# Two attentions of a four-stage chain: probabilities scaled on GpSimd in place of a transposed spread of reciprocals, with a new written-out order

## The chip, the core and the metric

The kernel runs on one core of one Trainium2 chip. The metric is the device time of one execution in microseconds (us); lower is better. The five engines are called by the names of the profile: PE (TensorE matmuls), PEld (TensorE weight loads), DVE (VectorE), ACT (ScalarE), POOL (GpSimd), and SP, which here only issues transfers.

## What is computed

Four cross-attention blocks run after each other on 32 sequences of 64 x 256, all in float32. The last block has two attentions of 16 heads with 16 columns each, then an MLP:

```
def attention(q, k, v, mask):
    scores = einsum('bhqd,bhkd->bhqk', q, k) / sqrt(HD)
    scores = scores * mask - 10000.0 * (1.0 - mask)
    probs = softmax(scores, axis=-1)
    return einsum('bhqk,bhkd->bhqd', probs, v)

ln_out = layernorm(hidden_states, ln1_s, ln1_b)
q, k, v = split(ln_out @ w_qkv + b_qkv, 3, axis=-1)
x = hidden_states + merge_heads(attention(q, k, v, ltor_mask)) @ w_ao + b_ao
ln_out = layernorm(x, ln2_s, ln2_b)
q, (k, v) = ln_out @ w_q + b_q, split(encoder_states @ w_kv + b_kv, 2, axis=-1)
x = x + merge_heads(attention(q, k, v, cross_mask)) @ w_co + b_co
x = x + gelu(layernorm(x, ln3_s, ln3_b) @ w1 + b1) @ w2 + b2
```

The blocks before it are an attention of 8 heads with 256 x 256 scores for each sequence (the largest part of the work), an attention of 16 heads, and one of 16 heads over the keys of two sources followed by an MLP.

## The kernel before, in words

The sequences are worked on in 16 pairs, counted from 0 to 15. For each pair the work is cut into stages with one letter each: `n`, `q`, `a`, `d` are the first block (norm, queries, scores with their softmax, and transposes with the product with the values), `k` makes keys and values from the context for three later attentions, `b` is the second block, `e` and `g` the third (attention and MLP), and `c`, `f` and `h` the last (self attention, cross attention, MLP). A pair passes through a/d, b, e, g, c, f and h one after the other. Each engine has a program for each stage and pair, cut into steps by `yield`.

What order the steps of different stages and pairs have on an engine is written out in the table `ORDER`: one string for each engine, a letter for each step, and `weave` follows it. `BANK` says in the same manner which of the seven PSUM banks each result goes to. Every engine runs its steps strictly in that order; between engines there are semaphores. The first block runs up to four pairs ahead (`AHEAD`), so that PE always has large pieces to fill waits with. At the end of the string for PE only the stages of the last pairs are left. There the letter `w` puts small matmuls (L1255) that compute nothing that is used; `IDLE_WORK` says how many there are behind the 32 of the start, and they wait until the first block of the last pair is done.

An attention of the stages b, e, c and f works on a pair thus (`pe_attention`, `dve_attention`, `act_attention`, and the helpers of POOL):

- PE writes the scores of all heads (L684) into four banks. DVE scales them into `T.p` (L1219 for f, L1170 for c), for c and f POOL adds the mask (L824), and DVE takes the maximum and subtracts it (L754, L759). All this is in two halves, r = 0 and 1, of 8 heads each, 128 x 512 elements.
- ACT takes the exponential in place (L788). DVE sums it (L763) and takes the reciprocal (L766).
- PE transposes the probabilities, four 128 x 128 blocks for a half (L698); ACT copies the result back over `T.p` (L795). PE multiplies it with the values (L711), the fill named "o".
- The probabilities of c, e and f are not divided by their sum before that. POOL spreads the reciprocals over the columns of their heads into `T.wide` (`pool_wide`, L835, two copies of 128 x 128), PE transposes these two blocks into the free half of the same bank (L716), ACT copies the product out (L799), and DVE multiplies it with the transposed reciprocals (L771).
- Stage b has the other form already: `pool_scale` (L844) multiplies each half of the probabilities with its reciprocals before they are transposed, and nothing has to be done to the product.
- PE projects the result (L725), the fill named "p", and DVE adds the residual (L781). The norm of the next stage follows (DVE, with one power of POOL, L886).

The places that the text speaks of:

```
            if not T in (B,):
                pe.wait_ge(T.s["wide"], T.at(i, "wide", KT))
                for f in range(KT):
                    last = pe.transpose(ps[:, D + f * P:D + (f + 1) * P], T.wide[:, f, :], ident[:, :])
```

Of the kernel before, what the change touches and what calls it, by code (L numbers as in the profile page):

```python
# [63 lines left out]
IDLE_WORK = 68  # L64
# [18 lines left out]
def transpose_fills():  # L83
    fills = []
    for u, j, n in units():
# [24 lines left out]
        "nkbsssbnssssfnssskndsnfbedndnkednnebknybfdnneefkfnenekydybbnbnekfkfdydnnkbynefnkbddnynenkfdykdffeybnbnednnkdfn"  # L110
        "ybkyfnbennbeefbkydnfkfeydyyyy"),
    "pe": (
        "wwwwwwwwwwwwwwwwwwwwwwswwwknwsnkswwwwwwqqnasnaakkkskdkddadndddaaddsdnsddaaddddqddqaadddkkdkddnanadbkdbddbndddd"
        "adadddbbabdndbaekeeddeeddqddddqaddekebeenanaedbebaddkgdkggndddggbbaabdcdbncecedccdddaadedecdcdcecdqqddfaddfdfd"
        "eeeenanbefbfdefdkkfkaagkkgddgkhgngbdddkhhckhhcccbbacbdddnbaddeaacececdddcedeqddfddddfqfddeeeebnaanefbfefdkdkka"
        "agfkgdggngdddbadhdcdkhndkcchccbkbabddcbkehecaaceddcddeheddqfddddfqfddeebeenanefafefbkfkkaagkkkggnddgghbdhkkhdc"
        "hnhcbccbddcabddddbaddeaaddeecdcdececqqddfddddfdfdeeeebanenafefbaafgkgdfgkkggnhkkdhbddkhckkcccddcadbhdbddabddcn"
        "hbddceaaceecddeeddfdddfdqfddeebeeanqebffaafedkfkkangkkgbdggngdhdkhhcbnhcccbhcddbaaddbkdkecdcddaacedecddededddf"
        "dddfqfddqneeeeaneffafbekfkkbdaagdkgggdgdkkbddhnkckhchchchacdbbdddnbaddcbcdeaaceeddcdeeddqfdddfdafddqneebeednae"
        "fbfefdkkagfdgkgkdknggbddaahkkhchndddbccdbcbddcadbkhhcedcaaceedcededddfdddfqfddqeeeennaefbfefbkfkkaaakkgkgdgdgh"  # L120
        "dnghbdkkchnccchddcabbddbddbhcceaddaacdededcededdfdddfdqfddqeeeenaeffnfebkkkaagbkfnkggdbdgkdgdhkaddchbckcbhchha"
        "cbddddbaddnccaaeddecdedeceqddfdddfdfddqnebeeeanaefbfefdkkfkagkkngbdkggnhgadhcdkccbchbcddbaadhchdbcddekddaacdee"
        "ddcdeeddfddddfdfqqdeeebenanaebffedfdkkfgaakgghndkggbdkhcnhckkcbcbddcaabdhbdhedkcdcddaacdedecddeeddfdddfdqfddee"
        "beeaqnebffefanaagkfgkdgdkgkghbddknkkhchcnccbddbcaabdhbhdedcdkcddaacedddedceeddqqdfdddfddfebenneebefafefkkfkaaa"
        "kdgkgdgdhggkhbdkchcccddcaabhhdbkcddcdbcbddecaaedfedfdfdeeddddddfffkkddkeebkbefebwwekhehhgkbbgbgbgegeeewwweckcc"
        "chkcweeewehwecwwecwwwcwwgcggfggfwwfwwwcwwwccwwwfccfwwwfkfcwwcwwwcwwwwchwwwhfwwwfwwfhhhffwwwwfwwwwfwwwwwwwwwwwh"
        "wwwhhhh"),
# [12 lines left out]
    "dve": (  # L140
        "nnsknkknnknnnsnnnsnasansaaskaksfaaakndanadnanaaandnsdaanasnananankddaaabkaakakddaaadnaaannanakdadbbbbbabbdbbab"
        "bdbannneaananaabadbnnaaeendaneaeeeeeddaeadekeaenaannaneaaegbgggbbbgdbbkbkabbdangnbbgbagnacccakcndabnbcanacadec"
        "cnakeccccaaccecnccadcdaacnecfeffaeefeeadfdaffefeefdnfeffaffeffafeagfdgkgngfhahgaahnhknagagkdnabgncccbnbebcbnbb"
        "hhkbbkabbbfchcacccadcncadaabccacacnccacneennacakdacffdfeeaefeekedfdeffeffdefefnaafffaefffaaegngkfggdbgannaaakf"
        "gagahnhhgdachnnccbbbcbnbabdfabnbhdbcbcbkabhncceccnccaacccbccanecakanckadkeackaffdaffeeeeedehfdeffdfeefefnfafff"
        "efffakengfagaggfaghhaakanangfangkhdbenhgabcnbbbbnbcckhcbhbbbnbnabhdncccccakacckddcabancaccaaadeccecaadnaceecff"
        "feaefebeddfeffdfefefeafknfafefaaegffggfgangaafagnkfahegnhhahagcnfcknchbbabdbbcbkbhbckbcdbbccbcakcadcncdnccckan"
        "aahcnnbckncnaaadceaaeacfdfafeefeeedfedffedfefefafeffnfaefffbaaaefagkgagfghhgankeaangbabhbnbgbbhbbngnbcccncnbhd"
        "bbdahckcncchccccaacncbnaaadnckcdacncakaeckafaaedcfaffdefeeeedfedffeffeefnffefnkfffdfaeakfaaeggfageghgaafahagdg"
        "hbnankgdcckahcbbbbncbnbbbnbkhahbcncbbhacccacdccdcancaacbccnacnananckeaeadcafdkffaeefeeeedfdaaffffedeanefffekff"  # L150
        "ffefaaegggfgnagdankfhaghghnedbkhgabbbcnbcbcbbcabnkbnabnbhbaanhacddacccnccaccnabcncchkccnacfkadaeceaakcafdffaee"
        "feeedfedfffefeefdffkeffnffenfaakefgaggngfaahgakabahnkghhgaannanndgcccbhbfcdbbknahbcbbcbkbnebbbcccacnccdccabcdc"
        "cncaaahnaaacedaaeakcfdfkfaeefeeedfedffefefefeffffnffdfaenkaegggfggaananknafbaghghbabbbbhbbnkhgcddcacbcbbfbaaeb"
        "kakhchcnnhaccccadcdccacabnacccacanadnbnenkaaecdakcfffeeaefeeefddffeffdefenffaaenffaefffaeagfgggknfgahnaakhhngb"
        "abbbbbnhgnknnbbdfngcccbcahebbdccabcchccnaccacnccccahcdbndaaakkakaaceaeaadcfffdbaefeeeedfefdffefdeeffneafaffafe"
        "kffaaeggggfngkfanahahdhngahgnkaangnabccbcnbbcbbdbbbbnhbbcchkecnfccacacaacdbccaccdnnkcncaahacbeaaeacdffdfkaefee"
        "eedfedffedffeefafeffffeffakegnggagafagnaakafhkhhggdaaahkngbcncbcbnnnbnbbcbbbdfbaehbccnkhbccnacccaccbaancdccabd"
        "cnhcknaaakeaacdeadckfffaeeeeefeeddfedfffefeeffefkfffeffkanafnegfahggaagegkahaahgahdgagccafchbcbdbbbhbcbcbbbkcc"
        "ccaabcabcccacackcdhcdkabacbcffafakfeaaeafdkffdafffeffeffeffefdedekedefekeefehbhbbhbbhebbegggbgbbgbbhgehgkbgcec"
        "cefceeeeececeeccececececcccecccegggggccfffhgfggcfccfcffffcffcfffffcccccfccccccfchhhcfhkcfffffhffffhfffffffhfff"  # L160
        "hhhhhhh"),
# [99 lines left out]
def build(nc, dram, out):  # L261
    ctx = ExitStack()
    with ctx:
# [405 lines left out]
        def pe_attention(T, i, values, dst_free):  # L669
# [900 lines left out]
```

## Time and profile before

| | us |
|---|---|
| median of three runs (lowest, highest) | 1190.07 (1185.77, 1190.25) |
| the profiled execution | 1190.05 |
| its span, first to last instruction | 1188.3 |
| PE busy (share of the span) | 1177.5 (99%) |
| DVE busy | 943.5 (79%) |
| ACT busy | 843.8 (71%) |
| POOL busy | 636.4 (54%) |

The times of engines overlap and do not add up. A matmul's end is modelled, so that the distance from one start to the next says more of PE's pace than a duration. Float32 matmuls appear as two records each, transposes as one.

### The profile page before, as it was taken

How to read it: one execution, taken by the hardware profiler on the slowest of the kernel's cores; microseconds unless marked ns; L12 is line 12 of the kernel's file. 1: busy time of each engine (PE TensorE's matmuls, PEld its weight loads, DVE VectorE, ACT ScalarE, POOL GpSimd, SP SyncE). 2: the span in 40 equal slices, each digit the busy share in tenths (PEclk: the TensorE clock that was granted, in tenths of full speed). 3: DMA queues.
4: the chain of work that ended last, by engine and by line, in shares of the span. 5: the costliest groups of instructions: out<-in, count | busy, mean ns of one | idle time of the engine just before them, and what ended most of it. 6: DMA issues, size and time to landing. Idle time of an engine off the chain costs nothing.

```text
span 1188.3 us, 35233 instructions
## 1 busy us (share of the span) xinstructions
PE 1177.5 (99%) x13192; PEld 973.2 (82%) x13192; DVE 943.5 (79%) x2282; ACT 843.8 (71%) x2273; POOL 636.4 (54%) x1003
## 2 busy tenths in 40 slices
PE   9999999999999999999999999999999999999998
PEld 8777788887887879888787887878888787888887
DVE  4788787978878787787969788797887979788764
ACT  3777786776777677687777868677686776866543
POOL 1654664646465464645656466464654555373341
PEclk8999999999999999999999999999999999999999
DMA  7400000000100000010000000010000100000000
GB/s 240 153 19 29 2 26 12 28 3 7 30 7 20 18 20 14 7 31 7 26 1 11 27 17 25 1 34 6 8 21 1 28 16 2 13 6 2 1 6 10
DMA packets 27623, 27.90 MB, mean 23 GB/s; under 512 B 11073, under 2 KB 25409, under 8 KB 26817
## 3 DMA queue, kind: packets, MB, share of 16 engines
q1 hardware_dynamic: 26240, 24.99, 6.9%
q8 instruction: 109, 1.79, 0.6%
q10 hardware_dynamic: 1216, 0.66, 0.3%
q14 instruction: 58, 0.47, 0.1%
HBM read 23.53 MB, written 2.10 MB: 22 GB/s over the span
## 4 chain that ended last, share of the span: by engine, by line
PE 95%; DVE 2%; ACT 1%; issue 1%; POOL 0%; POOLq 0%; ACTq 0%; DVEq 0%
PE bank L540 10%; PE bank L660 10%; PE attended L615 10%; PE bank L952 10%; PE bank L600 10%; PE bank L962 9%; PE bank L698 6%; PE bank L666 6%; PE bank L725 5%; PE bank L684 4%; PE bank L711 4%; PE bank L511 3%; PE bank L653 3%; PE bank L434 2%; PE attended L1255 2%; PE bank L716 1%
## 5 line engine op out<-in xcount | busy, mean ns | idle before, releaser
L587 POOL TENSOR_SCALAR p_a<-p_a,rec_a 128x256 f32<-128x256 f32 x512 | 246.0, 495 | 121.3 <-DVE rec_a L561 117.9
L576 ACT ACTIVATE p_a<-bank,nmax_a 128x256 f32<-128x256 f32 x512 | 237.3, 475 | 48.8 <-DVE nmax_a L555 47.8
L555 DVE TENSOR_REDUCE nmax_a<-bank 128x2 f32<-128x512 f32 x256 | 170.4, 679 | 15.3 <-PE bank L540 14.0
L600 PE MATMUL bank<-ident,p_a 128*128 128x128 f32 x1024 | 143.0, 275 | 0.3 <-POOL p_a L587 0.2
L540 PE MATMUL bank<-cc,q_a 64*128 64x256 f32 x1024 | 133.0, 390 | 0.4
L600 PEld LDWEIGHTS bank<-ident,p_a 128*128 128x128 f32 x1024 | 116.2, 142 | 17.2 <-issue 10.8
L615 PE MATMUL attended<-p_a,v_a 128*64 128x256 f32 x1024 | 125.8, 386 | 0.2 <-DVE p_a L633 0.2
L540 PEld LDWEIGHTS bank<-cc,q_a 64*128 64x128 f32 x1024 | 93.6, 186 | 24.6 <-issue 12.9
L576 ACT ACTIVATION_READ_ACCUMULATOR p_a<-bank,nmax_a 128x1 f32 x512 | 105.6, 206 | 0.0
L615 PEld LDWEIGHTS attended<-p_a,v_a 128*64 128x64 f32 x1024 | 67.2, 136 | 43.5 <-issue 14.6
L633 DVE COPY p_a<-bank 128x512 f32<-128x512 f32 x128 | 86.3, 679 | 7.3 <-PE bank L600 6.8
L648 ACT ACTIVATE p_a<-bank 128x512 f32<-128x512 f32 x128 | 75.7, 599 | 20.9 <-PE bank L600 20.2
L952 PE MATMUL bank<-h_xnT,wc 128*128 128x128 f32 x512 | 62.2, 276 | 0.5 <-ACT h_xnT L907 0.5
L952 PE MATMUL bank<-g_xnT,wb 128*128 128x128 f32 x512 | 61.7, 276 | 0.0
L952 PEld LDWEIGHTS bank<-h_xnT,wc 128*128 128x128 f32 x512 | 59.9, 192 | 1.7 <-ACT h_xnT L907 1.2
L952 PEld LDWEIGHTS bank<-g_xnT,wb 128*128 128x128 f32 x512 | 59.7, 192 | 0.8 <-ACT g_xnT L907 0.2
L962 PE MATMUL bank<-wc,h_hid 128*128 128x256 f32 x256 | 59.8, 380 | 0.0
L962 PE MATMUL bank<-wb,g_hid 128*128 128x256 f32 x256 | 59.7, 381 | 0.0
L523 ACT ACTIVATE q_a<-bank,bq 128x512 f32<-128x512 f32 x64 | 42.3, 686 | 24.0 <-PE bank L511 23.8
L844 POOL TENSOR_TENSOR b_p<-b_p,b_rec 128x512 f32<-128x512 f32 x32 | 33.6, 1053 | 46.3 <-DVE b_rec L766 46.3
L1136 POOL TENSOR_TENSOR e_p<-e_p,e_max 128x1024 f32<-128x1024 f32 x26 | 49.2, 1901 | 13.4 <-DVE e_max L754 13.3
L824 POOL TENSOR_TENSOR c_p<-c_p,self_add 128x512 f32<-128x512 f32 x32 | 41.8, 1311 | 20.0 <-DVE c_p L1170 19.9
(262 smaller groups left out, 2893.5 us busy)
## 6 DMA issues: line engine op xcount, KB each, us to landing
xx<-in_x SPq DMA_DIRECT2D x32, 128.0 KB, 2.8
cc<-in_ctx SPq DMA_DIRECT2D x32, 128.0 KB, 2.7
wc<-in_wc SPq DMA_DIRECT2D x3, 1024.0 KB, 12.1
k_c<-in_ctx SPq DMA_DIRECT2D x16, 128.0 KB, 2.3
wb<-in_wb SPq DMA_DIRECT2D x2, 1024.0 KB, 6.2
res_a<-in_x SPq DMA_DIRECT2D x16, 128.0 KB, 2.4
out<-y_out SPq DMA_DIRECT2D x16, 128.0 KB
wb<-in_wb SPq DMA_DIRECT2D x2, 512.0 KB, 4.9
```

Of the source, the lines that this page charges most:

```text
L540: ins = mm(bs[e][:, qt * D:(qt + 1) * D], q_a[rows_, j, n, qt * P:(qt + 1) * P], cc[rows_, z, n, :], start=True, stop=True)
L555: dve.tensor_reduce(nmax_a[:, n, e, :], ps[:, :].rearrange("p (q k) -> p q k", q=KT), AX.X, ALU.max, negate=True).then_inc(A.s["max"], 1)
L576: last = act.activation(p_a[:, j % 2, n, e, qt, :], ps[:, qt * D:(qt + 1) * D], ACT.Exp, bias=nmax_a[:, n, e, qt:qt + 1], accum_out=sum_a[ ...
L587: last = pool.tensor_scalar(p_a[:, j % 2, n, e, qt, :], p_a[:, j % 2, n, e, qt, :], rec_a[:, n, e, qt:qt + 1], 1.0, ALU.mult, ALU.mult)
L600: last = nc.tensor.transpose(ps[:, kt * D + qt * P:kt * D + (qt + 1) * P], p_a[:, j % 2, n, e, qt, kt * P:(kt + 1) * P], ident[:, :])
L615: last = mm(attended_bank[n * S:(n + 1) * S, 0:D], v_a[:, n, kt, h * S:(h + 1) * S], p_a[:, j % 2, n, e, kt, :], start=h == 0 and kt == 0, ...
L633: release(A, dve.tensor_copy(p_a[:, j % 2, n, 1, :, :], ps[:, :].rearrange("p (k q) -> p k q", k=KT)), i, ("x", u, 1))
L648: release(A, act.activation(p_a[:, j % 2, n, 0, :, :], ps[:, :].rearrange("p (k q) -> p k q", k=KT), ACT.Copy), i, ("x", u, 0))
L660: last = mm(ps[:, m * P:(m + 1) * P], w[:, k, m * P:(m + 1) * P], srcT[:, k, :], start=k == 0, stop=k == KT - 1)
L666: last = mm(ps[:, 0:D], srcT[:, k, :], w[:, k, :], start=k == 0, stop=k == KT - 1)
L952: last = mm(ps[:, m * P:(m + 1) * P], W["w1"][:, k, cols_], T.xnT[:, k, :], start=k == 0, stop=k == KT - 1)
L962: last = mm(ps[:, 0:D], T.hid[:, m, :], W["w2"][:, m, :], start=m == 0, stop=m == MT - 1)
```

## The change

Stages c and f take the form of stage b. Where the code asked for `T in (B,)` it now asks for `T in (B, C, F)`, and POOL runs `pool_scale` in place of `pool_wide` for both; e keeps the old form.

```
@@ pe_attention @@
-                    if T in (B,):
+                    if T in (B, C, F):
                         pe.wait_ge(T.s["scaled"], T.at(i, "scaled", r + 1))
                     else:
                         pe.wait_ge(T.s["exp"], T.at(i, "exp", r + 1))
...
-            if not T in (B,):
+            if not T in (B, C, F):
                 pe.wait_ge(T.s["wide"], T.at(i, "wide", KT))
                 for f in range(KT):
                     last = pe.transpose(ps[:, D + f * P:D + (f + 1) * P], T.wide[:, f, :], ident[:, :])
@@ dve_attention @@
-            if not T in (B,):
+            if not T in (B, C, F):
                 yield
                 dve.wait_ge(T.s["att"], T.at(i, "att", 1))
                 ps = wait_fill(T, dve, i, "o")
@@ act_attention @@
-                    if not T in (B,):
+                    if not T in (B, C, F):
                         act.wait_ge(T.s["sum"], T.at(i, "sum", r + 1))
...
-            if T in (B,):
+            if T in (B, C, F):
                 release(T, ins, i, "o")
@@ pool_c, pool_f @@
-            yield from pool_wide(C, i)
+            yield from pool_scale(C, i)
-            yield from pool_wide(F, i)
+            yield from pool_scale(F, i)
@@ tables @@
-IDLE_WORK = 68
+IDLE_WORK = 84
```

The strings of `ORDER` for all five engines and the string `BANK` are new. The counts of steps stay the same, but for 32 steps of DVE that are gone (the multiply of c and f in each pair) and 16 `w` more on PE. Lines of the new kernel stand one lower, as `BANK` is a line shorter.

On PE, the last f attention of the program (pair 15), from its scores (L684, then L683) to its projection (L725, then L724); `attended<-mean_of_all` are the matmuls of `w`. Before:

```order
L684 MATMUL bank<-f_kblk,f_qT 64x128 x16
L952 MATMUL bank<-h_xnT,wc 128x128 x8
L962 MATMUL bank<-wc,h_hid 128x256 x8
L698 MATMUL bank<-ident,f_p 128x128 x8
L1255 MATMUL attended<-mean_of_all 128x128 x4
L711 MATMUL bank<-f_p,f_v 32x64 x16
L716 MATMUL bank<-ident,f_qT 128x128 x2
L1255 MATMUL attended<-mean_of_all 128x128 x4
L725 MATMUL bank<-wc,f_yT 128x256 x2
```

and now:

```order
L683 MATMUL bank<-f_kblk,f_qT 64x128 x16
L951 MATMUL bank<-h_xnT,wc 128x128 x8
L961 MATMUL bank<-wc,h_hid 128x256 x8
L1254 MATMUL attended<-mean_of_all 128x128 x8
L697 MATMUL bank<-ident,f_p 128x128 x4
L1254 MATMUL attended<-mean_of_all 128x128
L697 MATMUL bank<-ident,f_p 128x128 x4
L1254 MATMUL attended<-mean_of_all 128x128 x2
L710 MATMUL bank<-f_p,f_v 32x64 x16
L1254 MATMUL attended<-mean_of_all 128x128
L724 MATMUL bank<-wc,f_yT 128x256 x2
```

The two transposes of the spread reciprocals are gone, and eight more matmuls of `w` stand ahead of the transposes of the probabilities, which now come in two pieces.

On POOL, the f attention of pair 14 and the c attention of pair 15, from the added mask of the one to the reciprocals of the other. Before:

```order
L824 TENSOR_TENSOR f_p<-f_p,m_add 128x512 x2
L815 TENSOR_TENSOR c_kblk<-c_kT,row_mask 128x512
L835 COPY f_qT<-f_rec 128x128 x2
L824 TENSOR_TENSOR c_p<-c_p,self_add 128x512 x2
L835 COPY c_qT<-c_rec 128x128 x2
```

and now:

```order
L823 TENSOR_TENSOR f_p<-f_p,m_add 128x512 x2
L814 TENSOR_TENSOR f_kblk<-f_kT,row_mask 128x512
L814 TENSOR_TENSOR c_kblk<-c_kT,row_mask 128x512
L843 TENSOR_TENSOR f_p<-f_p,f_rec 128x512 x2
L823 TENSOR_TENSOR c_p<-c_p,self_add 128x512 x2
L843 TENSOR_TENSOR c_p<-c_p,c_rec 128x512 x2
```

The two scalings stand where the two copies stood, ahead of the mask of c.

On PE, the f attention of a pair in the middle (pair 7), from its scores to the transposes of its first half. Before:

```order
L684 MATMUL bank<-f_kblk,f_qT 64x128 x16
L615 MATMUL attended<-p_a,v_a 64x256 x8
L511 MATMUL bank<-xx,wm 128x512 x2
L698 MATMUL bank<-ident,e_p 128x128 x16
L434 MATMUL bank<-wvo,cc 128x256 x8
L540 MATMUL bank<-cc,q_a 128x256 x4
L711 MATMUL bank<-e_p,e_v 32x64 x32
L716 MATMUL bank<-ident,e_qT 128x128 x2
L698 MATMUL bank<-ident,f_p 128x128 x4
```

and now:

```order
L683 MATMUL bank<-f_kblk,f_qT 64x128 x16
L614 MATMUL attended<-p_a,v_a 64x256 x8
L697 MATMUL bank<-ident,e_p 128x128 x16
L652 MATMUL bank<-ident,x 128x128 x2
L433 MATMUL bank<-wvo,cc 128x256 x4
L510 MATMUL bank<-xx,wm 128x512 x2
L433 MATMUL bank<-wvo,cc 128x256 x4
L539 MATMUL bank<-cc,q_a 128x256 x4
L710 MATMUL bank<-e_p,e_v 32x64 x32
L715 MATMUL bank<-ident,e_qT 128x128 x2
L659 MATMUL bank<-b_xT,wb 128x128 x4
L697 MATMUL bank<-ident,f_p 128x128 x4
```

Two transposes and one projection of stage b have moved in between the scores and the transposes of their probabilities.

## Rows read from the trace of the kernel before

**Rows 1.** The page, part 1: busy time of each engine, share, instructions.

```profile
PE 1177.5 (99%) x13192; PEld 973.2 (82%) x13192; DVE 943.5 (79%) x2282; ACT 843.8 (71%) x2273; POOL 636.4 (54%) x1003
```

**Rows 2.** Stretches: length, busy time of each engine, granted clock, DMA share, GB/s.

```profile
60.00:1050.00 990.00, 988.59 (x11217) 815.09 (x11214) 813.66 (x1967) 739.33 (x2009) 558.09 (x867) 1.00 0.06 15
...
1079.50:1188.30 108.80, 102.65 (x1150) 89.23 (x1148) 70.27 (x163) 52.40 (x103) 33.36 (x46) 1.00 0.02 5
```

**Rows 3.** Groups of PE: count | busy us, mean ns | idle before, releaser.

```profile
L600 PE MATMUL bank<-ident,p_a 128*128 128x128 f32 x1024 | 143.0, 275 | 0.3 <-POOL p_a L587 0.2
...
L698 PE MATMUL bank<-ident,b_p 128*128 128x128 f32 x128 | 18.7, 275 | 0.1
...
L716 PE MATMUL bank<-ident,f_qT 128*128 128x128 f32 x32 | 7.0, 301 | 0.0
...
L716 PE MATMUL bank<-ident,c_qT 128*128 128x128 f32 x32 | 7.0, 300 | 0.0
```

**Rows 4.** Timeline of PE, an f attention in the middle: start us, us, work.

```profile
659.40 0.44 PE L716 MATMUL bank<-ident,f_qT 128*128 128x128 f32 x2
659.67 1.06 PE L660 MATMUL bank<-b_xT,wb 128*128 128x128 f32 x8
```

**Rows 5.** Groups of POOL, same columns as rows 3.

```profile
L587 POOL TENSOR_SCALAR p_a<-p_a,rec_a 128x256 f32<-128x256 f32 x512 | 246.0, 495 | 121.3 <-DVE rec_a L561 117.9 <-ACT c_p L795 3.1
...
L844 POOL TENSOR_TENSOR b_p<-b_p,b_rec 128x512 f32<-128x512 f32 x32 | 33.6, 1053 | 46.3 <-DVE b_rec L766 46.3
...
L835 POOL COPY f_qT<-f_rec 128x128 f32<-128x128 f32 x32 | 8.6, 294 | 24.4 <-DVE f_rec L766 24.3
L835 POOL COPY c_qT<-c_rec 128x128 f32<-128x128 f32 x32 | 8.6, 296 | 32.1 <-DVE c_rec L766 32.1
```

**Rows 6.** Groups of DVE, same columns as rows 3.

```profile
L1170 DVE TENSOR_TENSOR c_p<-bank,self_mul 128x256 f32<-128x256 f32 x64 | 23.9, 416 | 22.4 <-PE bank L684 22.2
...
L771 DVE TENSOR_TENSOR c_yT<-c_yT,bank 128x256 f32<-128x256 f32 x16 | 6.7, 417 | 3.9 <-ACT c_yT L799 3.8
...
L939 DVE TENSOR_TENSOR f_kT<-bank,cols 128x256 f32<-128x256 f32 x16 | 6.6, 415 | 3.9 <-PE bank L660 3.9
```

**Rows 7.** Timeline of PE, last f attention and what precedes it (1160 to 1174).

```profile
1160.29 0.38 PE L653 MATMUL bank<-ident,f_yT 128*128 128x128 f32 x2
...
1169.31 1.36 PE L698 MATMUL bank<-ident,f_p 128*128 128x128 f32 x8
1170.51 1.06 PE L1255 MATMUL attended<-mean_of_all 128*128 128x128 f32 x8
1171.49 0.65 PE L711 MATMUL bank<-f_p,f_v 128*32 128x64 f32 x32
1172.08 0.44 PE L716 MATMUL bank<-ident,f_qT 128*128 128x128 f32 x2
1172.35 1.06 PE L1255 MATMUL attended<-mean_of_all 128*128 128x128 f32 x8
1173.45 1.13 PE L725 MATMUL bank<-wc,f_yT 128*128 128x256 f32 x4
```

**Rows 8.** Timeline of DVE, last f attention.

```profile
1159.36 0.41 DVE L879 TENSOR_SCALAR f_yT<-x,f_mv,f_rstd 128x256 f32<-128x256 f32 x1 [0.68 <-POOL f_rstd L886]
...
1169.29 0.69 DVE L763 TENSOR_REDUCE f_sum<-f_p 128x8 f32<-128x512 f32 x1
1170.01 0.20 DVE L766 RECIPROCAL f_rec<-f_sum 128x8 f32<-128x8 f32 x1
1170.13 0.63 DVE L763 TENSOR_REDUCE f_sum<-f_p 128x8 f32<-128x512 f32 x1
...
1172.97 0.42 DVE L771 TENSOR_TENSOR f_yT<-f_yT,bank 128x256 f32<-128x256 f32 x1 [1.76 <-ACT f_yT L799]
```

**Rows 9.** Timeline of ACT, last f attention.

```profile
1170.06 1.33 ACT L795 ACTIVATE f_p<-bank 128x512 f32<-128x512 f32 x2
```

**Rows 10.** One line's instructions on DVE: count, ns min/median/max, first and last start.

```profile
L759 DVE TENSOR_TENSOR c_p<-c_p,c_max x32: 642/692/1301, 136.3 to 1151.3; 128x512 f32<-128x512 f32 x32
```

More of the change, by code:

```diff
@@ L63 @@
 WARM_UP = 32
-IDLE_WORK = 68
+IDLE_WORK = 84
 SHIFTED_APART = 13
@@ new lines @@
+    "pool": (
+        "ssknaaaaanaaaaakaakkaaaakaaaaaaaabbaakaaeaaneaaeeeaaeaaggababkccnaaaacacacecceaaaffaegekffeeaffakaaghhkaccaaab"
+        "bkcccnaaaeccgaeafafaaeeffkeeaffakghaakhccaaabbckacacngaceaaceffaaaaeeffeekffkaghaahkacaacanacbbccakaceacaeaaff"
+        "aaeekffeegffaagakhhaakaccbcnbkaaccaaccaeaaefafaaeegffekeffkagaaahahkccabbacanckcacacaeagaaeffaaeekffeeffkagaha"
+        "kahccaaabcakbccnaaccaeaeaffaagaeekffeeffakaaaghhkcacaaabbancakcceaccaaaeffgaaeeffkkeeffaghhkaaaaaccbcbkaaccnac"
+        "acaeaaeaffgaaeeffeeffkakgaaahkhacckbacbaaccaeanccaaeaagffaaeefkfeeffkgaaakhahcabcbncaaccaccagkaaeaaeaffaaeefke"
+        "efakffaghhaakccbacabncaaccackgaaaaeeffaaaeeffeeffkgkaahhkaccaabcbncacaaccaaekgaaaefafaakffeeffkagaaahaakhccbca"
+        "bcccacaakeaaffaaegffaakkffkhehegbbekcecccgceeccgffccffkcffcccchhffffffhh"),
@@ new lines @@
+    "25412360125340156235435624350621436423540215643021530643650426136153601536042531620453205432054136205431523106"
+    "31054254256346546342150634502153416504316503421036241620153453654235046315043621504315602431562045341354210426"
+    "34102514025614014251302651024365214036521405120531642064506423056142301526431052643105264105326326432164312052"
+    "02640360103542103541026531042310246132045613213213024103251643265134256103546120342510324056235621352615362534"
+    "25310265431402034625301453260145632012124152415402164352164305261452361405261304520456210362130450465206425402"
@@ L190, in fill_places @@
+    "03425160136014356012453016530124653012340615240361245362450316240531234056134561345613452613452631452631456314"
+    "5623405621435602143560")
 def fill_places():
@@ L712, in pe_attention @@
                                           T.pt[:, r, c, 2 * g + f, b * S:(b + 1) * S], start=c == 0, stop=c == blocks - 1)
-            if not T in (B,):
+            if not T in (B, C, F):
                 pe.wait_ge(T.s["wide"], T.at(i, "wide", KT))
@@ L766, in dve_attention @@
                 dve.reciprocal(T.rec[:, r, :], T.sum[:, r, :]).then_inc(T.s["rec"], 1)
-            if not T in (B,):
+            if not T in (B, C, F):
                 yield
@@ L791, in act_attention @@
                     yield
-                    if not T in (B,):
+                    if not T in (B, C, F):
                         act.wait_ge(T.s["sum"], T.at(i, "sum", r + 1))
@@ L1182, in pool_c @@
             yield from pool_attention(C, i, self_add, lambda pool: ready(pool, i))
-            yield from pool_wide(C, i)
+            yield from pool_scale(C, i)
         def pe_f(i):
@@ L1238, in pool_f @@
             yield from pool_attention(F, i, m4_add, lambda pool: pool.wait_ge(F.s["mask"], F.at(i, "mask", 2)))
-            yield from pool_wide(F, i)
+            yield from pool_scale(F, i)
         def pool_h(i):
```

133 lines of the change are left out of this document (59 added, 74 removed).

## The prediction

> **What bounds the kernel now.** The busy times come first: PE 99%, DVE 79%, ACT 71%, POOL 54% of the span [rows 1]. A busy PE is partly a matter of modelled ends, so the stretches come next. From 60 to 1050 us PE is busy for 988.6 of 990 us at a granted clock of 1.00, that is 2.4 GHz, while POOL works 558 us, 56% [rows 2]. In that stretch PE alone sets the pace: less PE work is less time, as long as what feeds PE arrives. From 1079.5 on the first block is over. PE is again shown as nearly full (102.7 of 108.8 us), but part of that are the matmuls of `w`, and DVE, ACT and POOL have 65%, 48% and 31% to do [rows 2]. There the chain of one pair through e, g, c, f and h sets the time. So the change has to be priced twice: as PE work in the long part, as latency at the end.
>
> **The long part: what PE loses.** 64 transposes of spread reciprocals go, in 32 steps, two stages by 16 pairs [rows 3]. Their busy time is 7.0 + 7.0 = 14.0 us, but that counts the overlapping end of each. The distance of starts is what PE gets back: in a middle pair the step starts at 659.40 and the next work at 659.67 [rows 4], in the last one at 1172.08 and 1172.35 [rows 7]. That is 0.27 us a step, 0.135 a transpose; I take it, for the busy time would need PE to do nothing else meanwhile. 28 of the 32 steps lie ahead of the end, where I reckon c and f of pairs 14 and 15 by themselves: 28 x 0.27 = 7.6 us. Both bounds for all 32: 8.6 by starts, 14.0 by busy time.
>
> The Trainium skill (TensorE: Matmul & The Clock Gate, Part 4: PE-mode transpose) says that a transpose of this size takes about 275 ns in a kernel's context. The mean duration here agrees (300 ns), the distance of starts does not (135 ns); by the page's figure taken as cost, an estimate, the sum below would be about 8 us lower, near 1178.
>
> **What POOL and DVE get.** POOL gains 64 multiplies of 128 x 512 and loses 64 copies: 64 x (1.053 - 0.295) = 48.5 us [rows 5], 636 to 685 us, 58% of the span. That lies beside PE: in the long part POOL has 44% idle. DVE loses 32 multiplies of 0.417 us, 13 us [rows 6], which were off the path of PE and bring nothing there. ACT's copies lose a wait for the sum, which the new wait for the scaling covers; nothing.
>
> What is new in the long part is a longer chain from scores to transposes: they waited for the exponential and now wait for sum, reciprocal and scaling. Stage b has that form already, and PE sat idle for 0.1 us in all before its 128 transposes [rows 3]. The new order also leaves more room: in pair 7 two transposes and a projection of stage b stand between. I cost this at zero; its bounds are 0.1 us in all (stage b) and one whole scaling for each of the pairs, which is a rival below.
>
> **The end: what the chain pays.** The last f attention shows it. The second sum ends at 1170.13 + 0.63 = 1170.76 [rows 8]; the second copy of the transposed probabilities at 1170.06 + 1.33 = 1171.39 [rows 9], and the product starts at 1171.49 [rows 7]. In the new form the first reciprocal (1170.01 + 0.20 = 1170.21) [rows 8] starts a scaling of 1.05, the second follows at once: 2 x 1.05 = 2.1, to 1172.3. The second four transposes take about 0.65 (half of 1.36) [rows 7], their copy 0.65 (half of 1.33) [rows 9]: the product starts at about 1173.7, 2.2 us later. Behind it the way is shorter. Product to projection was 1173.45 - 1171.49 = 1.96 [rows 7]; of that fall away the transposes (0.27) and the multiply with its handshakes (1173.45 - 1172.97 = 0.48) [rows 7, 8]. Net 2.2 - 0.75 = **1.4 us** for an attention that nothing covers.
>
> - f of pair 15: +1.4, nothing beside it.
> - c of pair 15: +1.4, but the norm of f then waited already: its result was there at 1159.36 + 0.41 = 1159.77 [rows 8], its transposes came at 1160.29 [rows 7], behind half of an MLP. That 0.5 absorbs part: +0.9. The scalings of f (pair 14) that stand ahead of c's mask on POOL are about made up for by f's multiply (0.42) that leaves DVE's queue.
> - c of pair 14 lies beside e and g of pair 15. In the new order of DVE a third piece of c's scores stands ahead of e's first sum (0.4), and one bias of keys (0.4) ahead of g's norm [rows 6]: +0.8. f of pair 14 is covered by c of pair 15.
>
> Together +3.1 us. Its bounds: 0, if the chain has slack that I don't see, and 4 x 1.4 + 0.8 = 6.4 if nothing covers the two earlier ones.
>
> **Idle work.** 16 more `w`. Four of them took 1171.49 - 1170.51 = 0.98 us [rows 7], 0.245 each: 3.9 us. They stand where PE would wait, so I don't add them; they are a second reading of the same waits: 8.6 - 3.9 = 4.7 us gain.
>
> **Sum.** 1190.05 - 7.6 + 3.1 = **1185.5 us**, against the profiled execution, whose time lies 0.02 under the median of the runs. That is 0.4% less. About 0.5%, 6 us, is what a measurement of this kernel can tell from no change, so the likeliest case is just short of that, and its own range is 1182 to 1189.
>
> **Rivals.**
>
> *The end costs nothing.* If the waits at the end are there anyway and the longer chains fit in, all 32 steps count: 1190.05 - 8.6 = 1181.4. For it: DVE, ACT and POOL are less than two thirds busy there [rows 2]. Against: nothing stands between f of pair 15 and the output but its own chain. Chance 0.25.
>
> *Slower: POOL's queue holds up the first block.* POOL works in order. Its largest task is scaling the probabilities of the first block, 512 pieces of 0.495 us [rows 5], and PE waits for these next. A scaling of c or f that waits for its reciprocal holds all pieces behind it. POOL idles 121 us before those pieces, nearly all of it waiting for DVE [rows 5], so it has no stock of them in hand. If each pair holds PE for one scaling, 16 x 1.05 = 16.8: 1202. It decides from 4.5 / 14 = 0.32 us for each of the 14 pairs before the end; past that the kernel gets slower. Against it: PE waited 0.2 us in all for these pieces, with the 32 scalings of b in the same queue [rows 3, 5]. Chance 0.10.
>
> *No change: POOL and DVE get in each other's way.* DVE's subtraction of the maximum reads two tiles; its median is 0.69 us, but its longest instance took 1.30 [rows 10], 0.61 more. 64 more POOL multiplies of two tiles, each holding up one such DVE instruction, are 39 us more on DVE, to 970 us or 82%: no bound. If one in eight of these reaches PE, it is 64 / 8 x 0.61 = 4.9, and the time is 1190.4. The Trainium skill (SBUF — State Buffer, section "SBUF: two separate sides") states that VectorE and GpSimd lock a shared port pair for a whole instruction, a VectorE operation with two SBUF inputs included; the longest instance fits that. Against it: the median is near the minimum, so it is rare. Chance 0.15.
>
> **How the numbers follow.** Forecast 0.50, rivals 0.25, 0.10, 0.15. Faster by over 0.5% means below 1184.1: most of the first rival (0.22) and three tenths of the forecast (0.15), 0.37. Slower by over 0.5% means above 1196: the slower rival (0.09) and a rest for a far worse meeting of POOL and DVE (0.02), 0.11. Within: 0.52. The range takes in the cheap end and the third rival, 1180 to 1190.5, and leaves out the slower one and a little below.
>
> **What would show it.** Right: the group of L715 holds only e's 32 transposes; POOL's busy time near 685 us; PE idle before the transposes of c and f (L697) together below 2 us ahead of the last d; PE's long part shorter by about 7 us; the last f attention from its transposes' start to its projection longer than the old 4.1 us [rows 7]. Wrong: PE idle before the first block's transposes released by POOL (the queue rival), a mean of DVE's subtraction well over 0.8 us (the port rival), a granted clock below 1.00 in the last 110 us, or an end as short as before.

## The result and the profile after

The changed kernel takes 1196.04 us, median of five runs, against 1190.15 for the kernel before beside it: ratio over all runs 1.0076, interval 1.0058 to 1.0094 (of the two medians alone 1.0049). It is **slower by 0.8%** by that ratio, where 1185.5 was forecast; the range ended at 1190.5, and this side had a chance of 0.11. The profiled execution took 1198.49, with a span of 1196.7.

The times of one kernel can lie some 4 us apart, since the first 60 us of an execution last that much longer when the clock granted in them is 0.94 and not 1.00, and of the changed kernel's five runs two took 1195.8 and 1196.0 at a mean granted clock of 0.997, where the profiled one took 1198.49 at 0.996. So stretches of the profiled executions are compared from here on, and not whole times alone.

What page and stretches of the changed kernel show, to be laid beside [rows 1, 2] (same columns):

```profile
PE 1179.2 (99%) x13160; PEld 970.7 (81%) x13160; DVE 936.7 (78%) x2250; ACT 846.4 (71%) x2275; POOL 687.2 (57%) x1003
```

```profile
60.00:1050.00 990.00, 986.18 (x11192) 808.18 (x11193) 808.54 (x1940) 741.34 (x2006) 599.91 (x866) 1.00 0.06 17
...
1076.10:1196.70 120.60, 110.03 (x1220) 96.22 (x1218) 72.36 (x162) 55.53 (x111) 40.16 (x47) 0.99 0.02 5
```

Engine by engine the change did what it says: POOL has 51 us more, DVE 7 us less, PE 32 transposes fewer in each of two groups and 16 idle matmuls more. PE is still busy for 986 of 990 us. But in these 990 us it finished no more work than before, as a point shows that both programs must pass with the same work behind them: the scores of f of pair 13. In the kernel before,

```profile
1065.75 0.70 PE L684 MATMUL bank<-f_kblk,f_qT 32*64 32x128 f32 x32 [0.17 <-DVE f_qT L928]
```

and in the changed one,

```profile
1065.81 0.70 PE L683 MATMUL bank<-f_kblk,f_qT 32*64 32x128 f32 x32 [0.17 <-DVE f_qT L927]
```

the same microsecond, with 27 of the 32 removed steps already saved. This dividing point is used for all runs. "Long part" is from the first block's last product of pair 1 to the scores of f of pair 13, "end" from there to PE's last step.

| us | long part | end |
|---|---|---|
| before | 969.16 | 118.10 |
| after | 969.44 | 126.42 |

The spans differ by 8.4: -0.2 ahead of the long part, 0.3 in the long part, where -7.6 was forecast, and **8.3 at the end**, where +3.1 was.

At the end two views stand out. First PE, some 8 us behind the dividing point, in the changed kernel:

```profile
1074.25 1.95 PE L614 MATMUL attended<-p_a,v_a 128*64 128x256 f32 x16 [0.77 <-ACT p_a L647]
1076.13 1.09 PE L697 MATMUL bank<-ident,f_p 128*128 128x128 f32 x8
1080.42 0.71 PE L1254 MATMUL attended<-mean_of_all 128*128 128x128 f32 x4 [3.20 <-DVE x L640]
1081.06 0.83 PE L710 MATMUL bank<-f_p,f_v 128*32 128x64 f32 x32
1081.96 2.07 PE L665 MATMUL bank<-wc,k_cT 128*128 128x256 f32 x4
```

The first idle matmuls (`w`, L1254) wait 3.20 us for DVE's `x`, with ready work behind them: they write the bank `attended`, from which that `x` (the first block's output for pair 15) is still to be read. DVE comes to it late, behind the third attention's maxima:

```profile
1076.06 1.20 DVE L753 TENSOR_REDUCE e_max<-e_p 128x8 f32<-128x1024 f32 x1
...
1078.76 1.21 DVE L753 TENSOR_REDUCE e_max<-e_p 128x8 f32<-128x1024 f32 x1
1079.89 0.47 DVE L640 SCALAR_TENSOR_TENSOR x<-attended,out_bias,res_a 128x256 f32<-128x256 f32 x1
```

But it was no earlier in the kernel before, and stood behind the same operations. What has moved is `w` on PE, which there came more than 5 us after `x`:

```profile
1078.59 1.21 DVE L754 TENSOR_REDUCE e_max<-e_p 128x8 f32<-128x1024 f32 x1
1079.71 0.47 DVE L641 SCALAR_TENSOR_TENSOR x<-attended,out_bias,res_a 128x256 f32<-128x256 f32 x1
...
1085.38 0.71 PE L1255 MATMUL attended<-mean_of_all 128*128 128x128 f32 x4
```

Second the last f attention, to be read beside [rows 7]:

```profile
1170.14 0.70 PE L683 MATMUL bank<-f_kblk,f_qT 32*64 32x128 f32 x32
...
1176.11 1.95 PE L1254 MATMUL attended<-mean_of_all 128*128 128x128 f32 x16
1178.28 0.66 PE L697 MATMUL bank<-ident,f_p 128*128 128x128 f32 x4 [0.23 <-POOL f_p L843]
...
1179.29 0.66 PE L697 MATMUL bank<-ident,f_p 128*128 128x128 f32 x4
...
1180.67 0.65 PE L710 MATMUL bank<-f_p,f_v 128*32 128x64 f32 x32 [0.29 <-issue]
...
1181.82 1.13 PE L724 MATMUL bank<-wc,f_yT 128*128 128x256 f32 x4
```

From its scores to its projection it takes 11.68 us. Before it took 10.21, from these scores to the projection at 1173.45:

```profile
1163.24 0.70 PE L684 MATMUL bank<-f_kblk,f_qT 32*64 32x128 f32 x32
```

The transposes now follow POOL's scaling, which waits for the reciprocals:

```profile
1177.19 2.04 POOL L843 TENSOR_TENSOR f_p<-f_p,f_rec 128x512 f32<-128x512 f32 x2 [2.90 <-DVE f_rec L765]
```

The same distance for the others at the end: c of pair 15 11.83 (before 10.06), f of pair 14 12.73 (11.75), c of pair 14 13.20 (12.78).

### How the long part is split

A busy PE hides what it waits for, so the long part (1230 steps of PE in every version) was split. Each step is given the usual distance from its start to the next one's: the median, over the traces, for its kind and for the tile shapes (128 x 128, 64 x 128, ...) of the steps ahead of it and behind it. The sum is "work"; what is left of the elapsed time is "waits". The last column counts the steps that begin with another tile shape than the step ahead of them. The split is worked out, not shown by a view: good to about a microsecond for the kernels before and after, to a few for orders that lie far from both.

| | elapsed | work | waits | changes of tile shape |
|---|---|---|---|---|
| before | 969.2 | 964.5 | 4.6 | 391 |
| after | 969.4 | 960.3 | 9.1 | 402 |

The experiments below carry the same split.

### The profile page after: what moved, and what is told of

Same layout as the page of the kernel before. It is cut to its first block, busy times and chain, and to the rows that moved or that the text cites. A ratio compares the mean times of both kernels' runs of the same rounds, so it can differ in the third digit from the quotient of the medians.

```text
span 1196.7 us, 34988 instructions
## 1 busy us (share of the span) xinstructions
PE 1179.2 (99%) x13160; PEld 970.7 (81%) x13160; DVE 936.7 (78%) x2250; ACT 846.4 (71%) x2275; POOL 687.2 (57%) x1003
## 4 chain that ended last, share of the span: by engine, by line
PE 94%; DVE 3%; POOL 1%; issue 1%; ACT 1%; POOLq 0%; DVEq 0%
PE bank L659 11%; PE bank L539 11%; PE attended L614 10%; PE bank L599 10%; PE bank L951 10%; PE bank L961 9%; PE bank L665 6%; PE bank L697 6%; PE bank L724 4%; PE bank L683 4%; PE bank L710 4%; PE bank L652 3%; PE bank L510 3%; PE bank L433 2%; PE attended L1254 1%
## 5 line engine op out<-in xcount | busy, mean ns | idle before, releaser
L586 POOL TENSOR_SCALAR p_a<-p_a,rec_a 128x256 f32<-128x256 f32 x512 | 248.1, 503 | 112.8 <-DVE rec_a L560 112.6
L599 PEld LDWEIGHTS bank<-ident,p_a 128*128 128x128 f32 x1024 | 115.6, 142 | 21.5 <-issue 10.7
```

The costliest lines, as they stand in the source:

```text
L586: last = pool.tensor_scalar(p_a[:, j % 2, n, e, qt, :], p_a[:, j % 2, n, e, qt, :], rec_a[:, n, e, qt:qt + 1], 1.0, ALU.mult, ALU.mult)
L599: last = nc.tensor.transpose(ps[:, kt * D + qt * P:kt * D + (qt + 1) * P], p_a[:, j % 2, n, e, qt, kt * P:(kt + 1) * P], ident[:, :])
```

## The experiments

Each was timed beside the kernel before, which took between 1186 and 1191 us. Edits are against the changed kernel unless said otherwise; in the strings a letter is one step.

### The end: the first idle matmuls

`e1_w_later` moves two letters in PE's string, so that the first `w` stand behind ready work:

```
-"...ddddddddffwwfkkkfeebkbeebkehkehh..."
+"...ddddddddfffkkkfeebkbeebkwwehkehh..."
```

> The changed kernel with two matmul groups of idle work moved on PE: the first `w w`, which stood ahead of the transposes of f of pair 13's product, now stand behind b15.S and k15.v1. Theory A (the first `w` waits 3.2 us for DVE's x1 step of pair 15, since it writes the bank that x1 reads, and the half granted clock behind that wait costs about 1.7 us more): the 3.2 us idle row at `w` is gone, the granted clock of 1080 to 1085 us rises from 0.66 to about 1.00, and the time is about 1191 us, 5 below the changed kernel. Theory B (the end is long because of the longer chains of c and f alone, and the wait at `w` only takes the place of another wait): some other PE row at 1080 takes over the idle time, and the time stays at 1195 to 1197 us. In both the stretch from 60 us to the last piece of the first block's work does not change (within 1 us).

`e4_x1_first` leaves PE alone and brings DVE's `x` of pair 15 forward:

```
-"...dfeeeekedeefkheeheh..."
+"...dfeedeekeeefkheeheh..."
```

> The changed kernel with one DVE step moved: x1 of pair 15 now stands ahead of the maxima of e of pair 14 (directly behind its masks) and no longer behind them; PE's order is untouched, the first `w w` stand where they stood. Theory A (the first `w` waits for x1 only because x1 stands late on DVE): the wait at `w` falls from 3.2 us to under 0.8, and the time is about 1191.5 us. e of pair 14 is then 0.5 us later, which should not show. Theory B (the chains alone): no change, 1195 to 1197 us.

Measured: e1 1194.6, ratio 1.0046 [1.0026, 1.0066], end 122.4, **-4.0**. e4 1191.54, 1.0027 [1.0013, 1.0041], end 123.1, -3.3. The long part stays (969.4, 969.3). In e4 `x` comes before the idle matmuls want it, and they wait for nothing:

```profile
1072.88 0.48 DVE L640 SCALAR_TENSOR_TENSOR x<-attended,out_bias,res_a 128x256 f32<-128x256 f32 x1
...
1073.69 0.61 PE L1254 MATMUL attended<-mean_of_all 128*128 128x128 f32 x4
```

Two unlike edits that end the same wait give nearly the same gain: some four of the 8.3 us are that wait. The sizes are those of one profiled execution each; by whole times e4 lies clear of the changed kernel's interval, and e1's interval overlaps it.

Some of it is clock. In the changed kernel the stretch behind the 3.20 us of idle runs at a granted clock of 0.66, between the levels of 1.2 and 2.4 GHz, and the four matmuls of L665 above take 2.07 us, in e1 1.13. In e1 PE is idle for 0.79 us at this place (a copy of ACT), is full in the stretch that follows, and the clock stays at 1.00. So some 2.4 of the 4.0 are idle time and the rest the slower clock, an estimate. The stretch 1080 to 1085 of the changed kernel, then of e1:

```profile
1080.00:1085.00 5.00, 4.52 (x46) 3.65 (x47) 2.71 (x3) 2.22 (x6) 0.00 (x0) 0.66 0.00 0
```

```profile
1080.00:1085.00 5.00, 5.00 (x41) 4.61 (x40) 4.55 (x9) 4.61 (x13) 0.69 (x1) 1.00 0.00 0
```

### The end: idle matmuls, scalings, and the old order

`e7_fewer_w` is e1 without the 16 added `w` (8 ahead of the scores of c of pair 15, 8 ahead of the transposes of f of pair 15; `IDLE_WORK` 84 to 68).

> The kernel of e1_w_later without 16 of its idle matmuls: the eight ahead of the scores of c of pair 15 and the eight ahead of the transposes of f of pair 15 (68 are left, as many as before). Theory (idle work only fills waits, as the prediction took it): the time stays within 1 us of e1_w_later (1194.6), and PE stands idle about 2 us at each of the two places; if the granted clock falls there, 1 to 2 us longer. Rival (the idle matmuls stand on the path): 3 to 4 us shorter, 1191.

Measured: 1192.57, 1.0047 [1.0029, 1.0065]; end 122.4, as in e1. The added idle matmuls only fill waits.

`e3_one_head` is e1 with the scalings of c and f made short, which leaves seven of eight heads unscaled (the ends of lines are left out here):

```
-v = heads_of(T, r)
-pool.tensor_tensor(v, v, bc(bc(T.rec[:, r, :], 2, S), 1, T.blocks), ALU.mult)...
+n = HB if T is B else 1
+v = heads_of(T, r)[:, :, 0:n, :]
+pool.tensor_tensor(v, v, bc(bc(T.rec[:, r, 0:n], 2, S), 1, T.blocks), ALU.mult)...
```

> The kernel of e1_w_later in which POOL scales only one head of eight in each half of c and f (the other seven heads' probabilities are left unscaled: that part of the computation is left out). The order, the waits and the number of instructions stay; a scaling is 128 x 64 and costs POOL some 0.2 to 0.3 us in place of 1.05, so POOL has about 48 us less to do. Theory C1 (POOL's load brings the small waits of the long part): they vanish, the long part is 7 us shorter, and with the shorter scalings at the end the time is 1182 to 1185 us. Theory D (the order brings them): the long part keeps its length, only the end is shorter by the 4 to 6 us of scaling on its path: 1186 to 1188 us.

Measured: 1187.9, 1.0003 [0.9989, 1.0018]. Against e1 the long part is 1.0 shorter (968.4), the end 2.0 (120.4). So POOL's time for the scalings is 3 us of the whole. In the long part 0.8 of the 1.0 is one wait, behind c of pair 1, as PE shows it in the changed kernel:

```profile
214.46 1.13 PE L724 MATMUL bank<-wc,c_yT 128*128 128x256 f32 x4
...
216.43 1.20 PE L683 MATMUL bank<-e_kblk,e_qT 32*64 32x128 f32 x64 [0.84 <-DVE p_a L632]
```

and in e3:

```profile
210.75 1.13 PE L724 MATMUL bank<-wc,c_yT 128*128 128x256 f32 x4
211.95 1.20 PE L683 MATMUL bank<-e_kblk,e_qT 32*64 32x128 f32 x64
```

`e13_old_end` takes the changed kernel's strings up to the dividing point and the strings and form of the kernel before from there: c of pairs 14 and 15 and f of 13 to 15 spread their reciprocals, `IDLE_WORK` is 68. `scaling` is true for b, for c of pairs 0 to 13 and for f of pairs 0 to 12:

```
-if T in (B, C, F):
+if scaling(T, i):
```

> The changed kernel up to the scores of f of pair 13 (form and order: c of pairs 0 to 13 and f of 0 to 12 in the new form), from there on the kernel before: old form for the last c and f, old order, 68 idle matmuls. Ahead of that point both kernels have the same work behind them, and both traces reach it at 1065.0 us. Theory (the long part of the change wins nothing in sum, and all of the loss lies in the end): 1190 us, within 1.5 us of the kernel before. Rival (the long part leaves the queues of DVE, ACT and POOL later than PE's own time shows, and the end is long for that reason): 1193 to 1197. Rival (the long part does win some 3 us, as its last product of the first block shows): 1186 to 1187.

Measured: 1190.67, 1.0013 [0.9998, 1.0027]: the time of the kernel before. Long part 969.5, end 118.5. **All of the loss lies behind the dividing point**, and the changed long part is worth nothing.

### The long part: form and order apart

`e2_order_alone` keeps the changed order with the old form (on e1's strings):

```
-if T in (B, C, F):
+if T in (B,):
...
-yield from pool_scale(C, i)
+yield from pool_wide(C, i)
```

(the same for F), with the 32 letters of DVE's multiply put back, and six letters of POOL's string one to four places elsewhere. PE, ACT and SP keep theirs.

> The kernel of e1_w_later with the old form of c and f put back: their reciprocals are spread and transposed, DVE multiplies, POOL copies; all other steps keep the new order. So it is the new order without the new form. Theory C (the small waits of PE ahead of the first block's work, about 7.7 us in the long part, come from the scalings, by POOL's load or by the longer chain from scores to transposes): they vanish here, PE has its 7 us of transposes back, the long part is as long as in the changed kernel and the end is about 3 us shorter than in e1_w_later: about 1188 to 1189 us. Theory D (the new order itself brings them): they stay, the long part is 7 us longer than in the changed kernel, and the time is 1195 to 1198 us.

`e6_old_order` is the converse: the order of the kernel before, with the new form for c up to pair 13 and f up to pair 12. Only steps of c and f move, by 1 to 4 us: 81 of PE's 1447 steps other than `w`, where the change moves 434.

> The new form in the order of the kernel before: c has the new form in pairs 0 to 13 and f in pairs 0 to 12, 27 steps; the last c and f keep the old form, and the whole end keeps its old order and its 68 idle matmuls. Of the order, only what has to wait for the scalings is moved: transposes of probabilities, product and projection of c and f about 1 to 4 us later on PE, their copies on ACT (81 of 1447 PE steps change their place, where the changed kernel moved 434). Theory D (the long part of the changed kernel gained nothing because its new order costs what the form gives): here the form's gain stays, 27 x 0.27 = 7.3 us, 1183 us, at most 1.5 us of it lost at the moved steps: 1182 to 1185. Theory C (the longer chain through POOL eats the gain whatever the order): waits of PE in front of the transposes of c and f, 1188 to 1192 us.

| us | total | ratio | long part | work | waits | end |
|---|---|---|---|---|---|---|
| e2 | 1208.51 | 1.0152 [1.0128, 1.0176] | 980.5 | 968.0 | 12.5 | 125.7 |
| e6 | 1231.03 | 1.037 [1.035, 1.039] | 1013.5 | 962.5 | 51.0 | 118.1 |

Both went past what either theory expected of them (at most 1198 for e2, 1192 for e6). Read e2 against the changed kernel: in the same order the form saves 7.7 us of PE's work (968.0 to 960.3) and 3.4 of waits. Read it against the kernel before: the new order with the old form costs 11.3, as 3.5 of work and 7.9 of waits. Of these waits, PE's idle rows in e2 put 2.0 us down to the old form's multiply (L771), where it was put back; so 11.3 is not the price of the order alone. Read e6 against the kernel before: in the old order the form costs 44. Its waits name the place. Waits of PE from 60 to 1106 (what waited and for what: us in total, times, longest):

```profile
PE bank L703 <- POOL f_p L849: 7.1, 16, 0.9
PE bank L703 <- POOL c_p L849: 5.1, 9, 1.1
PE bank L716 <- issue: 4.5, 6, 1.5
```

(L703, L849 and L716 are the transposes, the scaling and the product with the values in that kernel.) PE waits 12.2 us for the scalings themselves; how the rest of the 51 divides is not shown, nor is what the 81 moved steps cost by themselves. So the longer chain is real; the new order is what hides it, and the order is not free.

### Is there an order that keeps the gain?

Eight further orders, with no other edit than in the strings, were made by the same rules for either form: steps moved past steps of other chains, so that less should wait. The old form began from the order before, the new form from e1's; "mixed" is new form with the old end, from the order of e6 in e10, of e13 in e15. (The expectations count changes of tile up to the first block's last product of pair 15: 398 before.) The first set (e8 to e10) moved some 300 of PE's steps, the second (e11, e12) some 250, the third (e14 to e16) some 160.

> The kernel before with nothing changed but the order: steps of PE, DVE, ACT and POOL moved by up to some ten places past steps of other chains, so as to take out the small waits of PE; the old form in all pairs, 68 idle matmuls. Theory O (the order of the four queues decides as much as the form): faster than before without any change of form, 1180 to 1187 us. Rival (the old order is as good as it gets, PE has 988.6 of 990 us of work in the long part): 1189 to 1193.

> The kernel of e1_w_later with its steps moved in the same manner (the new form in all pairs, 84 idle matmuls). Theory O: faster than the changed kernel by about as much as e8 is faster than before, plus the wait at the first idle matmul: 1183 to 1189, no better than e8. Rival F (in an order that suits it, the new form is ahead by what it takes from PE, 7 to 8 us less the chain at the end): 4 us or more under e8.

> The kernel of e6 (new form for c of pairs 0 to 13 and f of 0 to 12, old form and old idle work at the end) with its steps moved in the same manner. Theory O: the 12 us that PE waited for scalings of c and f in e6, and most of what followed from them, go; 1182 to 1189. Theory C (the chain through POOL eats the gain whatever the order): it stays above 1200 us.

> A second attempt at e8: the kernel before, old form in all pairs, 68 idle matmuls, with only the order of PE, DVE, ACT and POOL changed. This time an order was sought that has room: no more loads of ACT's function tables than before (64; e8 had 96, of 1.28 us each), and results ready some 0.1 us ahead of their use. Theory O (the order of the queues is worth more than the form): 1180 to 1187 us, with PE idle before the first block's work near zero. Rival (such shifts cost more than they bring, as in e8): over 1192.

> The same for e1_w_later: the new form in all pairs, 84 idle matmuls, order sought by the same rules (62 table loads). Theory O: within 5 us of e11 and at least 5 us under the changed kernel's 1196, 1182 to 1190. Rival F (the form is worth its 7 to 8 us of PE work once its order suits it): 4 us or more under e11. Rival (order of the changed kernel already suits its form): 1192 to 1197.

> The kernel before, old form in all pairs, only the order of PE, DVE, ACT and POOL changed; other than in e11, steps of one tile shape were kept together on PE (411 changes of tile in the long part; e11 had 473, before 398). Theory S (in e11 it was the changes of tile that cost the 20 us): the long part is again about as long as before, 982 us from the first block's last product of pair 1 to that of pair 15, within 4 us, and the time 1185 to 1191. Rival (any such reordering costs 20 us and more): 1205 and over.

> The kernel of e13 (new form for c of pairs 0 to 13 and f of 0 to 12, old end) with an order sought by the same rules (417 changes of tile). Theory S: its long part is shorter than e14's by the 7 us of transposes less what the 6 further changes of tile cost (about 1 us), so 4 to 6 us, and the time 1181 to 1187: the fastest of all. Rival (the form's gain always goes into waits): no faster than e14.

> The kernel of e1_w_later (new form in all pairs) with an order sought by the same rules (419 changes of tile). Theory S: the long part as e15's, the end about 3 us longer for the scalings of the last c and f: 1184 to 1190, at least 5 us under the changed kernel. Rival: 1194 and over.

| | total | ratio | long part | work | waits | changes of shape |
|---|---|---|---|---|---|---|
| e8 old form | 1272.7 | 1.0715 [1.0693, 1.0737] | 1051.1 | 978.5 | 72.6 | 461 |
| e9 new form | 1274.86 | 1.0724 [1.0697, 1.0751] | 1043.5 | 970.2 | 73.4 | 453 |
| e10 mixed | 1275.13 | 1.0735 [1.0712, 1.0758] | 1050.6 | 977.9 | 72.7 | 498 |
| e11 old form | 1214.95 | 1.0232 [1.0218, 1.0246] | 988.3 | 977.6 | 10.7 | 466 |
| e12 new form | 1216.73 | 1.0261 [1.0247, 1.0276] | 987.9 | 972.7 | 15.2 | 476 |
| e14 old form | 1201.2 | 1.0104 [1.0082, 1.0125] | 979.6 | 964.5 | 15.1 | 402 |
| e15 mixed | 1196.49 | 1.008 [1.0064, 1.0096] | 979.2 | 960.9 | 18.3 | 410 |
| e16 new form | 1204.95 | 1.0151 [1.0127, 1.0175] | 978.9 | 961.1 | 17.8 | 412 |

None beats the kernel before, and no version here beats both kernels. In the second and third set the long part is the same for both forms, within 1 us: the new form has 3 to 5 us less work, and 3 to 5 more of waits. In the first it is 7.6 shorter in the new form, and the whole time is not. Where the number of shape changes is near the kernel before's, so is the work of the old form (e14: 964.5 for both); where it grew by 75 (e11), the work grew by 13 us, and no wait shows it: PE is busy for all but 3 us of the stretch, with 190 matmuls fewer done in it than in [rows 2]. So keeping shapes together kept the work down in e14, as its theory had it; but the time went into waits (15.1) all the same, and e15 has no shorter long part than e14. The stretch in e11:

```profile
60.00:1050.00 990.00, 986.96 (x11027) 798.59 (x11026) 807.69 (x1927) 726.08 (x1972) 549.88 (x854) 1.00 0.05 15
```

## Why the prediction was wrong

**The long part, the saving: right.** "0.27 us a step" for 28 steps, 7.6; e2 beside the changed kernel gives 7.7 of work for the 27 steps ahead of the dividing point. Between the same neighbours a product of c or f takes mostly 0.585 us to the next step's start in the changed kernel, 0.86 in e2. The busy time, 14.0 for all 32, would have been wrong.

**The long part, "I cost this at zero": the step that failed.** The term asked only whether PE waits for a scaling, and there it was nearly right:

```profile
L697 PE MATMUL bank<-ident,c_p 128*128 128x128 f32 x128 | 18.9, 276 | 0.4 <-POOL c_p L843 0.3
L697 PE MATMUL bank<-ident,f_p 128*128 128x128 f32 x128 | 18.3, 277 | 0.6 <-POOL f_p L843 0.2
```

is 1.0 us before the transposes of c and f, and by e3 all of POOL's part in the long stretch is 1.0. What it left out is the price of the order that buys this: "the new order also leaves more room" was counted as cover alone. 434 steps stand elsewhere; by the split they have 3.5 us more work and 4.5 more waits, 1.0 of it the scalings. -7.7 + 3.5 + 4.5 = +0.3, and 0.3 was measured. The work goes with the tile shapes: counted from one matmul to the next, e2 has 18 more changes of shape than the kernel before, in the same form, and 18 x 0.17 (below) gives 3.1 of the 3.5, an estimate. That the order costs is shown by e2 (+11.3 with the old form) and by e13 (nothing gained up to the dividing point); how its 3.5 us of other waits divide is not known.

**The end, idle work: the second step that failed.** "They stand where PE would wait, so I don't add them" holds for the 16 added ones (e7: nothing). It missed that moved `w` can themselves wait, with ready work behind: 4.0 us by e1.

**The end, the chains: +3.1 forecast, +4.3 measured** (122.4 of e1 less 118.1). From scores to projection f of pair 15 is longer by 1.5, c of 15 by 1.8, f of 14 by 1.0, c of 14 by 0.4. Along the end the 4.3 us fall so: 1.0 ahead of the scores of c of pair 14 (nothing forecast), 0.4 from there to the scores of c of 15 (forecast 0.8), 1.4 on to the scores of f of 15 (0.9), and 1.5 on to its projection (1.4). So the chain of POOL's two scalings was priced rightly where nothing covers it, f of pair 14 was covered, and 0.4 of c of 15 was absorbed, as forecast. What the sum lacked is the 1.0 ahead of all four; it stays with the scalings made short (e3), and its cause is open. The sign for the chain, though, was badly chosen: from the transposes' start to the projection it takes 3.54 us, less than the old 4.1, since the scaling lies ahead of the transposes. The time has to be taken from the scores.

**The rivals.** The end did cost something. POOL's queue did not hold up the first block: PE waits 0.4 us in all for its pieces, and POOL still idles 112.8 before them, to be read beside [rows 3, 5]:

```profile
L599 PE MATMUL bank<-ident,p_a 128*128 128x128 f32 x1024 | 145.1, 276 | 0.8 <-POOL p_a L586 0.4
```

```profile
L586 POOL TENSOR_SCALAR p_a<-p_a,rec_a 128x256 f32<-128x256 f32 x512 | 248.1, 503 | 112.8 <-DVE rec_a L560 112.6
```

The right side was thus in the list with the wrong mechanism. DVE's subtraction of the maximum has a mean of 752 ns, under the 0.8 named as a sign, and under the 768 that it had before:

```profile
L758 DVE TENSOR_TENSOR c_p<-c_p,c_max 128x512 f32<-128x512 f32 x32 | 24.0, 752 | 0.6
```

Over DVE's operations that read from SBUF alone, the time above the median of their kind sums to 23.7 us, 18.9 before (worked out), and every one that is stretched by more than 60 ns overlaps an instruction of POOL. The Trainium skill (SBUF — State Buffer, "Who interferes with whom") says that a DVE instruction with two SBUF inputs contends with a GpSimd instruction that reads SBUF; the trace agrees for operations on two tiles, which have 7.8 us of the stretch (5.9 before). The larger part, 13.3 us (10.1 before), is on operations with one tile and scalars for each partition. Together it is some 5 us more, on an engine that has 22% to spare.

## What to carry to other kernels

Where PE is full and the order is written by hand, a form that saves work on PE but lengthens a chain must be priced with the order that it needs: run the new order with the old form, and the new form in the old order, before either is credited with the difference. Compare at a point that both programs pass with equal work behind them, and the last pairs apart. Filler work needs the same look as real work: what bank it writes, and who still has to read that.

## What the runs showed of the hardware

**A change of tile shape costs PE some 0.17 us.** By the medians of the split, the four transposes of the first block take 0.437 us to the next start between steps of their own shape, 0.094 more when the next step has another (64 x 128, 128 x 64, 32 x 64, 128 x 32), and 0.056 more when the one ahead had. Its scores (64 x 128) take 0.863, and 0.10 more for each such neighbour. So a change costs the steps on both sides of it 0.16 to 0.19 together. Transposes show their share in the changed kernel, 0.44 us ahead of a step of their own shape and 0.52 ahead of one of 128 x 64:

```profile
699.87 0.60 PE L599 MATMUL bank<-ident,p_a 128*128 128x128 f32 x4
700.39 1.95 PE L614 MATMUL attended<-p_a,v_a 128*64 128x256 f32 x16
...
706.38 0.60 PE L599 MATMUL bank<-ident,p_a 128*128 128x128 f32 x4
706.82 0.60 PE L697 MATMUL bank<-ident,c_p 128*128 128x128 f32 x4
```

No wait shows it, and PE counts as busy. It is enough for e11: 75 more changes, 13 us more work, 0.17 each. The work is summed from the same medians, so this is no separate proof; but e11's long part is 19 us longer, and PE's idle rows in it name only 2.0 us. The Trainium skill (TensorEngine Tiling (Array Packing), Key Properties) says that changing the tiling mode drains TensorE; the rows agree that a change costs time, and do not show that it is a drain.

**The order also sets how often ACT changes its table.** A load takes 1283 ns. The kernel before has 64, e8 96: two rows of the kernel before,

```profile
L979 ACT ACT_TABLE_LOAD x32 | 41.1, 1283 | 0.6
...
L576 ACT ACT_TABLE_LOAD x18 | 23.1, 1283 | 2.8 <-PE bank L540 2.5
```

and the same in e8,

```profile
L979 ACT ACT_TABLE_LOAD x48 | 61.6, 1283 | 0.9
...
L576 ACT ACT_TABLE_LOAD x30 | 38.5, 1283 | 9.7 <-PE bank L540 9.3
```

so the free mixing of stages puts 41 us more on ACT. It does not explain e8's 72.6 us of waits by itself: e9 has 82 loads and e10 86, and their waits are the same (73.4 and 72.7).
